# Transposing the normalised input with DMA transfers instead of TensorE and VectorE, in a linear-attention and feed-forward block

## The chip, the cores and the metric

The kernel runs on all 8 cores of one Trainium2 chip. Each core takes one of the 8 sequences of the batch, and no core exchanges data with another. Every core has five engines that run their own instruction streams: TensorE (PE, with its weight loads as PEld), VectorE (DVE), ScalarE (ACT), GpSimd (POOL) and SyncE (SP), and 16 DMA engines that serve the queues of SP and POOL. The metric is the device time of one execution on the slowest core, in microseconds. Profile times are counted from the first instruction of the profiled execution.

## The reference

One sequence is 4096 tokens of 1024 features. The block computes a gated attention with a running state, a squared-ReLU feed-forward network whose output is turned into a count of spikes, and multiplies the two:

```python
xn = layernorm(x)                                 # (4096, 1024) per core
q, k = phi(xn @ W_Q.T), phi(xn @ W_K.T)           # phi(u) = elu(u) + 1, 8 heads of 64
v    = xn @ W_V.T
gate = sigmoid(xn @ W_g_w.T + W_g_b)
S = g*S + outer(k_t, v_t); z = g*z + k_t          # per token, per head
s = ((S.T q_t) / (z.q_t + eps) * gate) @ W_O.T
h = square(relu(xn @ W_fc.T)); y = h @ W_proj.T   # 1024 -> 4096 -> 1024
spikes = 5 steps of a leaky threshold on y
out = x + s * silu(mean(spikes))
```

The projections contract over the 1024 features, so TensorE needs normalised x with the features on the partitions, while layernorm works with the tokens on the partitions. The transpose between the two is what is changed.

## The kernel before

A chunk is 128 tokens (`CH`), and two chunks (`ST`) make a superset, so a core has 32 chunks and 16 supersets. The program has two parts. In the first, for each superset, the chunks are normalised and transposed (`ln`), projected with wq, wk, wv and wg (`proj`), and each chunk is run through the attention (`attn`). The results, transposed x and the gated attention output, are stored in DRAM (`xr_s`, `yb_s`). In the second part, `ffn` loads them back per superset, runs both feed-forward products and the output product, and stores the result. During the first part POOL issues the loads of all weights, cast from f32 to bf16; those of `fc` and `pj` are needed only in the second part.

`ln(c)` takes a chunk in these steps. SP loads x into `XB[c % 2]` (512 KB). ACT reads it twice, once for the sum and once for the squares; both passes write their full-width output, which nobody uses, into `XN[c % 2]` (lines 418 and 423, recorded at the helper's line 377). POOL works out the scale and writes normalised x in bf16 into `XN[c % 2]` (line 431). TensorE transposes the eight 128x128 blocks of XN into PSUM bank 3 (`tps`, line 367), and VectorE copies them into `XR[s % 2]` (line 440), eight pieces of 128 columns with a step of 256. After a superset's second chunk, SP stores XR to `xr_s` (256 columns of each of 8 feature blocks, 512 KB).

`proj(s)` reads XR for all four projections. Query and key go through `phi`: ACT makes relu and exp of a PSUM bank into the tiles `E`, VectorE joins the two into `QF` or `KF` (line 479), and only then is the bank free; three banks go round (`pbank`). Value goes to `V65` by ACT, the gate to `TH` by ACT. `attn(c)` transposes K on TensorE into bank 3 (line 525, evacuated on line 527), makes scores (line 539, masked into `AT` on line 541), the chunk's output (line 556, divided on lines 559 to 565 into `YN`), the state's update (`SBD`, line 583), and transposes YN through bank 3 into `YB` (line 589).

No order is written by hand. `Prog.op` records every operation with its reads and writes, and `Prog.place` plays the program with an estimated duration for each engine operation, and for each DMA a time on its queue plus 2 us, and lists on each engine the ready operation of the lowest priority number. The engines run these lists strictly in order, and each operation waits for semaphores of what it depends on. A changed estimate or a removed operation thus changes the order on all engines. SP's list holds every transfer but the weight loads, and a transfer that must wait holds up all behind it.

In SP's and ACT's lists a tile is named with its buffer: XN_75 and XN_76 are the two XN buffers (of even and odd chunks), XB_73 and XB_74 the two XB, XR_77 and XR_78 the two XR.

Of the kernel before, what the change touches and what calls it, by code (L numbers as in the profile page):

```python
# [11 lines left out]
P = 128  # L12
D = 1024
# [4 lines left out]
CH = 128  # L18
ST = 2
TT = ST * CH  # L20
# [18 lines left out]
def t_act(n, ap=0):  # L39
    return 0.18 + n / 1200 + 0.09 * ap  # L40


def t_pool(n):
    return 0.2 + n * 0.00186


def t_mm(n, k=1):
    return k * (max(n, 150) / 2400 + 0.0025)
# [187 lines left out]
def build_program(T):  # L236
# [4 lines left out]
    pr = Prog()  # L241
# [107 lines left out]
    def bankr(i):  # L349
        return bank[i].at()  # L350

    def b16(i):
        return bank[i][:].bitcast(BF16)
# [10 lines left out]
    def tps(lst, r, w):  # L364
        def f(e):
            for (o, i) in lst:
                last = e.transpose(o, i, identb[:])  # L367
            return last
        return pr.op("PE", t_mm(P) * len(lst), f, list(r) + [identb.at()], w)
# [3 lines left out]
    def soon():  # L373
        return len(pr.ops) + late["n"]

    def act(dur, out, in_, func, r, w, **kw):
        return pr.op("ACT", dur, lambda e: e.activation(out, in_, func, **kw), r, w,  # L377
                     prio=soon())

    def vop(dur, f, r, w):  # L380
        return pr.op("DVE", dur, f, r, w, prio=soon())

    def gop(dur, f, r, w):
        return pr.op("POOL", dur, f, r, w)

    def dma(eng, dst, src, key, r, w, nbytes, cast=False, prio=None):
        rate = 300e3 if cast else 180e3
        lat = ("sw" if cast else "hw", nbytes / rate)
        return pr.op(eng, 1.0 if eng == "POOL" else 0.1,
                     lambda e: e.dma_start(out=dst, in_=src), r, w, key=key, lat=lat,  # L390
                     prio=prio)

    def dreg(name, i):
        return ("D" + name, i, i + 1, 0, P)

# [17 lines left out]
    def ln(c):  # L413
        xb, xn, st = XB[c % 2], XN[c % 2], stats[c % 2]
        s, cc = c // ST, c % ST
        xr = XR[s % 2]
        dma("SP", xb[:], x_d[c], f"xb{c % 2}", [dreg("x", c)], [xb.at()], P * D * 4)
        act(t_act(D) + 0.19, xn[:], xb[:], AF.Identity, [xb.at()], [xn.at(), st.at(0, 1)],
            accum_out=st[:, 0:1])
        gop(0.25, lambda e: e.tensor_scalar(out=st[:, 1:2], in0=st[:, 0:1], scalar1=-1.0 / D,  # L420
                                            scalar2=0.0, op0=ALU.mult, op1=ALU.add),
            [st.at(0, 1)], [st.at(1, 2)])
        act(t_act(D, 1) + 0.19, xn[:], xb[:], AF.Square, [xb.at(), st.at(1, 2)],
            [xn.at(), st.at(2, 3)], bias=st[:, 1:2], accum_out=st[:, 2:3])
        gop(0.25, lambda e: e.tensor_scalar(out=st[:, 3:4], in0=st[:, 2:3], scalar1=1.0 / D,
                                            scalar2=EPS_LN, op0=ALU.mult, op1=ALU.add),
            [st.at(2, 3)], [st.at(3, 4)])
        gop(1.0, lambda e: e.tensor_tensor(out=st[:, 4:5], in0=st[:, 3:4], in1=MHALF[:],  # L428
                                           op=ALU.pow),
            [st.at(3, 4), MHALF.at()], [st.at(4, 5)])  # L430
        gop(t_pool(D), lambda e: e.tensor_scalar(out=xn[:], in0=xb[:], scalar1=st[:, 1:2],  # L431
                                                 scalar2=st[:, 4:5], op0=ALU.add,
                                                 op1=ALU.mult),
            [xb.at(), st.at(1, 2), st.at(4, 5)], [xn.at()])
        tb = 3
        tps([(b16(tb)[:, k * P:(k + 1) * P], xn[:, k * P:(k + 1) * P]) for k in range(8)],
            [xn.at()], [bankr(tb)])
        xr3 = xr[:].rearrange("p (a b) -> p a b", b=TT)[:, :, cc * CH:(cc + 1) * CH]
        pt3 = b16(tb).rearrange("p (a b) -> p a b", b=P)
        vop(0.69, lambda e: e.tensor_copy(out=xr3, in_=pt3), [bankr(tb)],  # L440
            [xr.at(k * TT + cc * CH, k * TT + (cc + 1) * CH) for k in range(8)])
        if cc == ST - 1:
            dma("SP", xr_s[s], xr[:], f"xs{s % 2}", [xr.at()], [dreg("xr", s)], P * 8 * TT * 2)

# [58 lines left out]
    def attn(c):  # L503
# [89 lines left out]
        if cc == ST - 1:  # L593
            dma("SP", yb_s[s], yb[:], f"ys{s % 2}", [yb.at()], [dreg("yb", s)], P * 4 * TT * 2)
# [45 lines left out]
    for c in range(ST):  # L640
        ln(c)
# [6 lines left out]
    for s in range(nst):  # L648
        if s == 0:
            for c in range(ST, min(nch, 2 * ST)):  # L650
                ln(c)
        proj(s)
        if s == 0:
            wload_big(0, NFT)
            for j in range(0, 24, 2):
                wload(pj, pj_d, j * D, (j + 2) * D, f"pj{j}")
        for c in range((s + 2) * ST, min(nch, (s + 3) * ST)):
            ln(c)
        for cc in range(ST):
            attn(s * ST + cc)  # L660
# [144 lines left out]
```

How the kernel before makes its waits and increments, by code:

```python
        def run(e, name):  # L190
            for waits, o in progs[name]:
                held = None
                if waits and name != "PE" and o.key is None:
                    held = waits[0]
                    waits = waits[1:]
                for src, v in waits:
                    if src in dsem:
                        e.wait_ge(dsem[src], v * 16)
                    else:
                        e.wait_ge(sems[src], v)
                ins = o.fn(e)
                if held is not None:
                    src, v = held
                    ins.wait_op(dsem[src] if src in dsem else sems[src],
                                v * 16 if src in dsem else v, "sem-ge")
                if o.key is not None:
                    ins.then_inc(dsem[o.key], 16)
                else:
                    ins.then_inc(sems[name], 1)
            if name == "SP":
                for k in keys:
                    e.wait_ge(dsem[k], last[k] * 16)
```

## Time and profile before

| | us |
|---|---|
| median of three runs | 1368.79 (lowest 1367.91) |
| the profiled execution, its own time | 1367.02 |
| its span, slowest core | 1365.5 |
| spans of the eight cores | 1360.6 to 1365.5 |
| granted TensorE clock, mean of a core | 0.980 to 0.984 |

The profile is that of core 6. It has a first part up to about 398 us, the attention, and a second part of 16 nearly equal supersets of the feed-forward network. The first part itself has two stages: up to about 150 us the weight loads keep the DMA engines busy, after that a loop of one superset repeats. In the rows, a granted clock of 1.00 is the 2.4 GHz level of TensorE, and lower means are mixtures with 1.2 GHz.

### The profile page before, as it was taken

The page shows a single profiled execution, that of the slowest core. Times are in us where ns is not written, and L with a number is a line of the kernel's source. Part 1 is how long each engine was busy: PE and PEld are TensorE (multiplying, and loading weights), DVE is VectorE, ACT ScalarE, POOL GpSimd, SP SyncE. Part 2 cuts the span into 40 slices and gives each one's busy share as a digit, 9 for nine tenths or more (in the row PEclk, how much of TensorE's full clock was granted, in tenths as well). Part 3 has the DMA queues.
Part 4 walks back from the last instruction along what each step waited for, and adds up shares of the span by engine and source line. Part 5 has one row for each costly group of instructions (what it writes and reads, how often), then busy time and mean ns, then how long its engine had stood idle before and what let it go on. Part 6 is the DMA issues. An engine that isn't in the chain of part 4 may idle for free.

```text
span 1365.5 us, 22336 instructions; the slowest of 8 cores (1360.6 to 1365.5 us)
## 1 busy us (share of the span) xinstructions
PE 1264.1 (93%) x9474; PEld 869.3 (64%) x9474; DVE 667.6 (49%) x1101; ACT 399.7 (29%) x698; POOL 254.5 (19%) x303
## 2 busy tenths in 40 slices
PE   0767999999989999999999999999999999999993
PEld 0556677777766666666666666666666666666661
DVE  0245576667652626345362644626264462635535
ACT  2543566656321212122121222222222221212211
POOL 2633454344210101010110101101010110101011
PEclk9988999999999999999999999999999999999997
DMA  9999632222340112020111101021010201201010
GB/s 157 208 194 215 156 103 92 94 93 86 78 124 1 37 65 70 16 70 16 70 55 48 70 16 70 16 70 69 32 70 16 70 31 71 70 17 70 1 62 31
DMA packets 30054, 99.09 MB, mean 73 GB/s; under 512 B 4099, under 2 KB 4100, under 8 KB 29956
## 3 DMA queue, kind: packets, MB, share of 16 engines
q1 hardware_dynamic: 23908, 75.64, 15.9%
q0 software_dynamic: 6048, 22.02, 10.3%
q8 instruction: 76, 1.25, 0.4%
q14 instruction: 22, 0.18, 0.0%
HBM read 90.31 MB, written 29.36 MB: 88 GB/s over the span
## 4 chain that ended last, share of the span: by engine, by line
PE 85%; DMA 6%; DVE 4%; ACT 2%; POOL 1%; issue 1%; SPq 0%; POOLq 0%; DVEq 0%
PE pb L360 84%; DMA XB<-x_tok 6%; PE pb L367 1%; ACT XN L377 1%; DVE AC L723 1%; DVE YB L589 1%; DVE QF L479 1%; DVE K L527 1%; DVE AT L541 1%; POOL XN L431 1%; ACT E L377 0%; SPq L390 0%; DVE SBD L583 0%; POOL stats L428 0%; POOL QG L515 0%
## 5 line engine op out<-in xcount | busy, mean ns | idle before, releaser
L360 PE MATMUL pb<-XRF,fc_sb 128*128 128x256 bf16 x4096 | 527.5, 273 | 0.0
L360 PE MATMUL pb<-pj_sb,H 128*128 128x512 bf16 x2048 | 525.4, 379 | 0.6
L360 PEld LDWEIGHTS pb<-XRF,fc_sb 128*128 128x128 bf16 x4096 | 401.3, 98 | 149.3
L690 DVE TENSOR_TENSOR H<-RL,pb 128x512 bf16<-128x512 bf16 x256 | 175.3, 685 | 421.0 <-ACT RL L377 421.0
L377 ACT ACTIVATE RL<-pb 128x512 bf16<-128x512 f32 x256 | 152.9, 597 | 640.4 <-PE pb L360 640.4
L360 PEld LDWEIGHTS pb<-pj_sb,H 128*128 128x128 bf16 x2048 | 199.4, 98 | 146.1 <-issue 3.9
L740 POOL TENSOR_TENSOR OT<-OT,XO 128x512 f32<-128x512 f32 x64 | 93.6, 1483 | 875.7 <-DVE OT L737 875.7
L723 DVE SCALAR_TENSOR_TENSOR AC<-YS,AC 128x1024 bf16<-128x1024 f32 x128 | 170.3, 1346 | 0.0
L360 PE MATMUL pb<-XR,wk_sb 128*128 128x256 bf16 x512 | 68.5, 283 | 13.3 <-DVE DN L559 7.7
L360 PE MATMUL pb<-wo_sb,YBF 128*128 128x512 bf16 x256 | 64.6, 387 | 14.7 <-DVE OT L737 14.7
L360 PE MATMUL pb<-XR,wq_sb 128*128 128x256 bf16 x512 | 69.4, 285 | 1.6 <-DVE XR L440 1.0
L360 PE MATMUL pb<-wv_sb,XR 128*128 128x512 bf16 x256 | 64.2, 397 | 4.1 <-DVE QF L479 4.1
L360 PEld LDWEIGHTS pb<-XR,wk_sb 128*128 128x128 bf16 x512 | 49.5, 101 | 21.9 <-issue 15.2
L440 DVE COPY XR<-pb 128x1024 bf16<-128x1024 bf16 x32 | 22.0, 688 | 76.3 <-PE pb L367 76.0
L360 PE MATMUL pb<-XR,wg_sb 128*128 128x256 bf16 x512 | 58.9, 273 | 0.0
L360 PEld LDWEIGHTS pb<-XR,wq_sb 128*128 128x128 bf16 x512 | 48.7, 102 | 11.5 <-issue 2.0
L360 PEld LDWEIGHTS pb<-XR,wg_sb 128*128 128x128 bf16 x512 | 49.9, 98 | 8.9
L711 DVE COPY YS<-pb 128x512 f32<-128x512 f32 x32 | 20.6, 685 | 66.7 <-PE pb L360 66.7
L360 PEld LDWEIGHTS pb<-wo_sb,YBF 128*128 128x128 bf16 x256 | 25.3, 99 | 43.1 <-issue 17.1
L377 ACT ACTIVATE XN<-XB 128x1024 bf16<-128x1024 f32 x32 | 33.8, 1056 | 55.1 <-DMA XB<-x_tok 50.7
L727 DVE SCALAR_TENSOR_TENSOR GG<-TG,AC 128x1024 bf16<-128x1024 bf16 x32 | 39.1, 1225 | 20.4 <-ACT TG L377 20.4
L377 ACT ACTIVATE TG<-AC 128x1024 bf16<-128x1024 bf16 x32 | 33.7, 1053 | 48.7 <-DVE AC L723 48.6
(71 smaller groups left out, 869.2 us busy)
## 6 DMA issues: line engine op xcount, KB each, us to landing
XB<-x_tok SPq DMA_DIRECT2D x32, 512.0 KB, 4.3
XO<-x_tok SPq DMA_DIRECT2D x32, 512.0 KB, 4.9
out<-OT SPq DMA_DIRECT2D x32, 512.0 KB, 3.2
fc_sb<-fc POOLq DMA_DIRECT2D x16, 512.0 KB, 27.2
xr_s<-XR SPq DMA_DIRECT2D x16, 512.0 KB, 3.5
pj_sb<-pj POOLq DMA_DIRECT2D x16, 512.0 KB, 63.3
XRF<-xr_s SPq DMA_DIRECT2D x16, 512.0 KB, 3.2
yb_s<-YB SPq DMA_DIRECT2D x16, 256.0 KB, 2.1
```

Source lines behind the costliest of these rows:

```text
L360: last = e.matmul(o, l, rh, start=st, stop=sp, tile_position=tp)
L367: last = e.transpose(o, i, identb[:])
L377: return pr.op("ACT", dur, lambda e: e.activation(out, in_, func, **kw), r, w, prio=soon())
L431: gop(t_pool(D), lambda e: e.tensor_scalar(out=xn[:], in0=xb[:], scalar1=st[:, 1:2], scalar2=st[:, 4:5], op0=ALU.add, op1=ALU.mult), [xb.a ...
L440: vop(0.69, lambda e: e.tensor_copy(out=xr3, in_=pt3), [bankr(tb)], [xr.at(k * TT + cc * CH, k * TT + (cc + 1) * CH) for k in range(8)])
L479: vop(t_dve_psum(FH), lambda e, b=b, eb=eb, lo=lo, hi=hi: e.scalar_tensor_tensor(out=dst[:, lo:hi], in0=bank[b][:], scalar=0.0, in1=eb[:], ...
L527: vop(t_dve_psum(FH), lambda e: e.tensor_tensor(out=k2[:].rearrange("p (h w) -> p h w", w=DKH), in0=b16(tb)[:, 0:FH].rearrange("p (h w) -> ...
L690: vop(t_dve_psum(FH), lambda e: e.tensor_tensor(out=h2[:], in0=rl[:], in1=bank[b][:], op=ALU.mult), [rl.at(), bankr(b)], [h2.at()])
L711: vop(t_dve_psum(FH), lambda e, t=t, ys=ys: e.tensor_copy(out=ys[:, FH:D], in_=bank[t * 2 + 1][:]), [bankr(t * 2 + 1)], [ys.at(FH, D)])
L723: vop(t_dve_sb(D), lambda e, ys=ys, ac=ac, k=k: e.scalar_tensor_tensor(out=ac[:], in0=ys[:], scalar=THS[k], in1=ac[:], op0=ALU.is_gt, op1= ...
L727: vop(t_dve_sb(D), lambda e, ac=ac, tg=tg, gg=gg: e.scalar_tensor_tensor(out=gg[:], in0=tg[:], scalar=1.0, in1=ac[:], op0=ALU.add, op1=ALU ...
L740: gop(t_pool(FH), lambda e, ot=ot, xo=xo, lo=lo, hi=hi: e.tensor_tensor(out=ot[:, lo:hi], in0=ot[:, lo:hi], in1=xo[:, lo:hi], op=ALU.add), ...
```

## The change

The eight TensorE transposes and the VectorE copy of each chunk are removed. In their place SP issues one DMA with transposition, from `XN[c % 2]` straight into the chunk's columns of `XR[s % 2]`, both in SBUF. It has a semaphore per parity of the chunk (`xt0`, `xt1`). The planner takes 0.4 us for its issue on SP, and 1.75 us in the queue (262,144 bytes at 150 GB/s) plus the 2 us of every DMA. XN is now read by a transfer, and XR written by one.

```diff
+    def dmat(dst, src, key, r, w, nbytes):
+        return pr.op("SP", 0.4, lambda e: e.dma_start(out=dst, in_=src, transpose=True), r, w,
+                     key=key, lat=("hw", nbytes / 150e3))
@@ ln(c)
-        tb = 3
-        tps([(b16(tb)[:, k * P:(k + 1) * P], xn[:, k * P:(k + 1) * P]) for k in range(8)],
-            [xn.at()], [bankr(tb)])
         xr3 = xr[:].rearrange("p (a b) -> p a b", b=TT)[:, :, cc * CH:(cc + 1) * CH]
-        pt3 = b16(tb).rearrange("p (a b) -> p a b", b=P)
-        vop(0.69, lambda e: e.tensor_copy(out=xr3, in_=pt3), [bankr(tb)],
-            [xr.at(k * TT + cc * CH, k * TT + (cc + 1) * CH) for k in range(8)])
+        dmat(xr3, xn[:], f"xt{c % 2}", [xn.at()],
+             [xr.at(k * TT + cc * CH, k * TT + (cc + 1) * CH) for k in range(8)], P * D * 2)
```

On SP, at the start of the program, before the change (after the loads of the small constants):

```order
L390 DMA XB_73<-x_tok 128x1024
L390 DMA XB_74<-x_tok 128x1024
L390 DMA XB_73<-x_tok 128x1024
L390 DMA XB_74<-x_tok 128x1024
L390 DMA xr_s<-XR_77 128x2048
L390 DMA XB_73<-x_tok 128x1024
```

and after it, from the same row:

```order
L390 DMA XB_73<-x_tok 128x1024
L390 DMA XB_74<-x_tok 128x1024
L394 DMA_TRANSPOSE XR_77<-XN_75 128x8x128
L390 DMA XB_73<-x_tok 128x1024
L394 DMA_TRANSPOSE XR_77<-XN_76 128x8x128
L390 DMA XB_74<-x_tok 128x1024
L390 DMA xr_s<-XR_77 128x2048
L394 DMA_TRANSPOSE XR_78<-XN_75 128x8x128
L390 DMA XB_73<-x_tok 128x1024
```

Each transfer with transposition stands just ahead of the load that reuses its chunk's XB, and the one of the second chunk stands behind a load of x.

On ACT, in the repeating loop, before the change, from one superset's last gate (TH) to the exponentials of the next one's query (E):

```order
L377 ACTIVATE TH_87<-pb,bgh 128x256 x4
L377 ACTIVATE XN_75,stats_67<-XB_73 128x1024
L377 ACTIVATE XN_76,stats_68<-XB_74 128x1024
L377 ACTIVATE E_80<-pb 128x512
L377 ACTIVATE XN_75,stats_67<-XB_73,stats_67 128x1024
L377 ACTIVATE E_81<-E_80 128x512
L377 ACTIVATE XN_76,stats_68<-XB_74,stats_68 128x1024
L377 ACTIVATE E_82<-pb 128x512
L377 ACTIVATE E_79<-E_82 128x512
```

and after it, from the same place:

```order
L377 ACTIVATE TH_87<-pb,bgh 128x256 x4
L377 ACTIVATE E_80<-pb 128x512
L377 ACTIVATE E_81<-E_80 128x512
L377 ACTIVATE E_82<-pb 128x512
L377 ACTIVATE XN_75,stats_67<-XB_73 128x1024
L377 ACTIVATE E_79<-E_82 128x512
L377 ACTIVATE E_80<-pb 128x512
L377 ACTIVATE XN_75,stats_67<-XB_73,stats_67 128x1024
L377 ACTIVATE XN_76,stats_68<-XB_74 128x1024
L377 ACTIVATE E_81<-E_80 128x512
```

The first pass over the next even chunk, which writes into XN_75, moved behind three of the query's ACT operations and stands ahead of the fourth.

On TensorE, in the same loop, before the change, from the gate projection on:

```order
L360 MATMUL pb<-XR_78,wg_sb 128x256 x32
L367 MATMUL pb<-identb_sb,XN_75 128x128 x8
L360 MATMUL pb<-QF_84,KF_86 128x128 x8
L360 MATMUL pb<-XR_77,wq_sb 128x256 x8
L367 MATMUL pb<-identb_sb,XN_76 128x128 x8
L360 MATMUL pb<-XR_77,wq_sb 128x256 x8
L360 MATMUL pb<-SBD,QG_93 128x130
```

and after it:

```order
L360 MATMUL pb<-XR_78,wg_sb 128x256 x32
L367 MATMUL pb<-identb_sb,KF_86 128x128 x4
L360 MATMUL pb<-QF_84,KF_86 128x128 x8
L360 MATMUL pb<-XR_77,wq_sb 128x256 x24
L360 MATMUL pb<-SBD,QG_93 128x130
```

The two groups of eight are gone, K's transpose (KF) moved up to the front, and the chunk's output (SBD, QG) now comes behind 24 matmuls of the query instead of 16.

## Rows read from the trace of the kernel before

**Rows 1.** The page: busy time by engine, and the last chain by line.

```profile
PE 1264.1 (93%) x9474; PEld 869.3 (64%) x9474; DVE 667.6 (49%) x1101; ACT 399.7 (29%) x698; POOL 254.5 (19%) x303
PE pb L360 84%; DMA XB<-x_tok 6%; PE pb L367 1%; ACT XN L377 1%; DVE AC L723 1%; DVE YB L589 1%; DVE QF L479 1%; DVE K L527 1%; DVE AT L541 1%; POOL XN L431 1%; ACT E L377 0%; SPq L390 0%; DVE SBD L583 0%; POOL stats L428 0%; POOL QG L515 0%
```

**Rows 2.** Windows: length, busy per engine, granted clock, DMA share, GB/s.

```profile
50.00:150.00 100.00, 79.58 (x682) 58.65 (x683) 46.12 (x110) 47.84 (x89) 43.81 (x67) 0.85 1.03 203
150.00:360.00 210.00, 195.21 (x2040) 154.65 (x2039) 142.93 (x369) 123.10 (x228) 90.83 (x126) 1.00 0.31 98
400.00:1340.00 940.00, 939.39 (x6353) 620.46 (x6352) 432.73 (x525) 196.52 (x314) 88.55 (x60) 1.00 0.14 48
```

**Rows 3.** The chain in order of time, the loop: start, length, what.

```profile
162.93 5.22 PE pb L360 x40
168.15 0.45 PE pb L367 x8
...
169.91 0.45 PE pb L367 x8
...
182.76 5.22 PE pb L360 x40
...
361.21 5.22 PE pb L360 x40
```

**Rows 4.** Timeline of PE, one superset: start, length, what, wait and releaser.

```profile
208.19 0.40 PE L360 MATMUL pb<-QF,KF 64*128 64x128 bf16 x8
208.52 1.05 PE L360 MATMUL pb<-XR,wq_sb 128*128 128x256 bf16 x8
209.40 0.61 PE L367 MATMUL pb<-identb_sb,XN 128*128 128x128 bf16 x8
...
210.72 0.22 PE L360 MATMUL pb<-SBD,QG 128*128 128x130 bf16 x1
...
211.20 0.39 PE L367 MATMUL pb<-identb_sb,KF 128*128 128x128 bf16 x4
...
216.39 0.38 PE L367 MATMUL pb<-identb_sb,KF 128*128 128x128 bf16 x4 [0.42 <-DVE YB L589]
216.99 0.22 PE L360 MATMUL pb<-SBD,QG 128*128 128x130 bf16 x1 [0.22 <-DVE AT L541]
...
218.33 1.03 PE L360 MATMUL pb<-XR,wk_sb 128*128 128x256 bf16 x8 [0.70 <-DVE DN L559]
```

**Rows 5.** Costliest groups of the page: the copy into XR.

```profile
L440 DVE COPY XR<-pb 128x1024 bf16<-128x1024 bf16 x32 | 22.0, 688 | 76.3 <-PE pb L367 76.0
```

**Rows 6.** DMA issues from 200 to 225 us: count, size, us to landing.

```profile
XB<-x_tok SPq DMA_DIRECT2D x2, 512.0 KB, 3.7
yb_s<-YB SPq DMA_DIRECT2D x2, 256.0 KB, 2.0
```

**Rows 7.** ACT's E by tile: ns min/median/max, first and last start.

```profile
L377 ACT ACTIVATE E<-pb x64: 573/597/598, 45.6 to 377.6; 128x512 bf16<-128x512 f32 x64
```

**Rows 8.** Timeline of PE from 36.5 to 42 us.

```profile
37.59 1.01 PE L367 MATMUL pb<-identb_sb,XN 128*128 128x128 bf16 x8 [3.21 <-POOL XN L431]
```

**Rows 9.** DMA issues of SP from 33 to 144 us.

```profile
XB<-x_tok SPq DMA_DIRECT2D x12, 512.0 KB, 11.2
xr_s<-XR SPq DMA_DIRECT2D x5, 512.0 KB, 15.1
yb_s<-YB SPq DMA_DIRECT2D x3, 256.0 KB, 11.3
```

**Rows 10.** Timeline of SP's queue from 121 to 124 us.

```profile
121.36 0.33 SPq L390 DMA_DIRECT2D XB<-x_tok  x1
123.02 0.33 SPq L390 DMA_DIRECT2D xr_s<-XR  x1
```

**Rows 11.** DMA issues of the same stretch.

```profile
XB<-x_tok SPq DMA_DIRECT2D x1, 512.0 KB, 14.1
xr_s<-XR SPq DMA_DIRECT2D x1, 512.0 KB, 16.7
```

## The prediction

> **What bounds the kernel now.** I read the page's busy times and its last chain first. TensorE is busy 93% of the span, and its L360 matmuls alone are 84% of the chain; the loads of x (XB) are 6%, the transposes of L367 1% [rows 1]. The share is a mean over stages, so the second view is the table of windows [rows 2]. From 400 to 1340 us TensorE is busy 939 of 940 us. That is the feed-forward part; the change touches nothing there. From 150 to 360 us TensorE is busy 195 of 210 us at the full clock and the DMA engines have 31% to do. From 50 to 150 us TensorE is busy only 80 of 100 us at a mixed clock of 0.85, and the DMA share is 1.03, that is all they have. So there are two stages to cost, a loop bound by TensorE and a start bound by transfers.
>
> Third, the chain in order of time gives the loop's period: the row of 40 matmuls stands at 162.93, 182.76 and last at 361.21, ten periods of 19.83 [rows 3]. In each the transposes stand on the chain twice with 0.45, so 0.90 us. Fourth, TensorE's timeline in one period shows its only waits, all for VectorE: 0.42, 0.22 and 0.70, together 1.34 [rows 4].
>
> **The loop, part by part.** *Removed from TensorE:* 2 x 0.45 = 0.90 us a period on the engine that sets the end. *Removed from VectorE:* two copies of 0.688 [rows 5]. VectorE has 143 of 210 us to do [rows 2], so this counts only through TensorE's three waits. At best all three go, 0.90 + 1.34 = 2.24 a period. But the copies come right behind the groups of transposes, the second of them at 209.40, while the waits stand seven us later, at 216.39 to 218.33, behind operations of VectorE that the change leaves [rows 4]. I therefore take a value close to the sure part: 1.0 us a period. Ten periods give 10 us; the bounds are 9.0 and 22.4.
>
> *Added:* two transfers a period, of 256 KB each. Nothing in this trace transposes by DMA, so its time to landing has to be bounded. The nearest row by size and queue is the store of YB: 256 KB out of SBUF in 2.0 us [rows 6]. A load of x has twice the bytes and takes 3.7. But the transposing transfer moves 1024 pieces of 128 columns (256 bytes), where YB's store has rows of 2 KB, so 2.0 is the lower bound and 3.7 is no upper one. I take about 4. On the DMA engines, with 31% to do, there is room.
>
> *What a late landing would delay.* The transfer itself has plenty of time: it is issued when `proj` of superset s has read XR, and XR is wanted again a whole period later. XN is the tighter buffer. ACT's first pass over the next even chunk writes into XN, so it waits until the transfer has read it, and in ACT's new order this pass stands ahead of an exponential of the query; behind that come QF on VectorE, the bank that it frees, and TensorE. How much time is there? The transfer of the even chunk can go out when the gate's matmuls end. From there to the pass, TensorE does K's transpose (0.39 by its row), the scores (208.19 to 208.52: 0.33), 24 matmuls of wq at 0.88 for eight (208.52 to 209.40), one chunk's output (210.72 to 211.20: 0.48), scores again (0.33), and the last eight (0.88): 5.05 us [rows 4]. ACT's relu of 0.60 comes on top [rows 7]: 5.6 us. A landing of 4 is inside this, so I cost the added transfers at nothing in the loop. The cover is 1.6 us thick. Each us beyond 5.6 costs up to one us a period, ten in all, since ACT, VectorE and TensorE follow each other behind it.
>
> *SP's queue.* SP issues in order. The store of XR waits for both landings, and behind it stand the load of x into XB_73, YB's store and the load into XB_74. In the loop these loads have a period of 19 us for 3.7 us of transfer, so a wait of some 4 us is hidden.
>
> **The start.** Here the transfer is on the path at once. Projection can begin when the second chunk is transposed, at 37.59 + 1.01 [rows 8], and copied, 0.69 on: 39.3. In the new order the second chunk's transfer is issued where the transposes began, at 37.6, and stands in the queue behind a load of x. Under the weight loads, a load takes 11.2 us to land (median of 12), and the first of them goes out where that stretch begins, at 33 [rows 9]. It is in by 44, and the transfer follows it. At the earliest that is 45.5, a delay of 6 us; the latest I allow is 37.6 + 11.2 = 48.8, or 9.5. I take 6.
>
> After that, the question is whether the queue has room. Two transfers issued at 121.36 and 123.02 [rows 10] land 14.1 and 16.7 us later [rows 11], at 135.5 and 139.7: under load the queue passes one transfer per 4.2 us. From 33 to 144 us it carries 12 + 5 + 3 = 20 transfers [rows 9], 84 of 111 us, so 27 are free. Ten transposing transfers fall into this stretch, one for each load of x but the last two. At a half slot each (half the bytes) they need 21 us, which fits; at a full slot (YB's store with half the bytes lands no sooner than a load, 11.3 against 11.2) 42, which leaves 15 over. One row speaks for each, the bytes for the half and YB's landing for the whole, so I take the middle: 31.5, of which 4.5 are over. With the 6 of the beginning the start costs 10. Bounds: 0, if the other waits for x swallow it, and 9 + 15 = 24.
>
> **The sum.** The profiled execution took 1367.0 (span 1365.5 and 1.5 around it). 1367.0 - 10 + 10 = 1367. The median of the runs is 1.8 higher, so 1369 for it. The loop wins and the start gives it back: 2% is 27 us, and that is about what can be told from no change here. Bounds of the hidden case: 1367 - 22 + 0 + 2 = 1347, and 1367 - 9 + 24 + 2 = 1384.
>
> **The rivals.**
>
> *A. The landing is too late for XN (slower).* Place: ACT's first pass into XN in the loop. For it: the pieces of 256 bytes, an eighth of YB's rows, and that ACT, VectorE and TensorE stand in series behind the pass. Against it: 69% of the DMA engines' time is free in the loop. If the transfer lands after 11.2 us, as a load does under the weights [rows 9], a period grows by 11.2 - 5.6 = 5.6, ten by 56, and the time is 1369 + 56 = 1425. It eats the loop's gain at a landing of 6.6 us, and passes 2% over the median at 5.6 + (1396 - 1369)/10 = 8.3. The Trainium skill has a rule that speaks for this: "VectorE: DVE Perf Modes", in "The three transpose paths", gives 1309 ns for one 128x128 bf16 block by DMA against 390 ns by TensorE, and advises TensorE where a PSUM destination is OK. If eight blocks went one after another at that figure, a landing would be an estimated 10.5 us and the time about 1418. The rows here differ from its TensorE figure, eight transposes in 0.45 us in a running stream; no run so far shows the DMA figure. Another page, "Advanced Engine Details and Errata", "X-Bar Transpose (TRN2)", says that such transfers are as fast as regular ones, which would be the forecast.
>
> *B. The start pays more (slower).* Place: SP's queue under the weight loads. For it: DMA share 1.03, and that small pieces may take turns with the weights' packets one by one. Against it: 27 us of the queue are free, and TensorE waits there anyway. Two slots for each transfer, 84 us less the 27, give 57 + 6 in place of 10, and the time is 1369 + 53 = 1422; one slot gives 1380. In between, 1400. It passes 2% when each transfer takes 5.8 us of the queue (27 free, 31 over, shared by ten).
>
> *C. The waits for VectorE go too and the start costs nothing (faster).* 1347. For it: VectorE loses 1.4 us a period. It can't reach 1341, 2% under the median, without a gain outside these rows.
>
> *D. Nothing is gained,* because TensorE only waits longer in the new order, for VectorE: 1369 + 10 = 1379. It is part of the forecast's range.
>
> **How the numbers follow.** Forecast with D, 1350 to 1384: 0.54. A: 0.25, of which three quarters are over 1396. B: 0.16, of which six tenths are. C: 0.05, of which a third would be under 1341. Slower: 0.19 + 0.10 = 0.29. Faster: 0.02. Within 2%: 0.69. The range from 1347 to 1419 leaves out the upper half of A (0.12), the top of B (0.03) and a bit of C (0.02). The likeliest case by itself lies between 1350 and 1384.
>
> **What would show it.** L367 with XN and L440 must be gone from TensorE and VectorE, and DMA_TRANSPOSE stand 32 times in SP's issues. *Landing:* its median from 160 to 350 us, under 5.6 for the forecast, over 8.3 for A. *Loop:* the period in the chain, 18.8 for the forecast; over 20 with an ACT wait "XN <- DMA XR" (or that transfer's name) for A. *Start:* the first wq matmul at 45 to 46, and the loop's beginning near 150; B would have it at 170 or later, with transfers of x over 15 us. *Second part:* 16 supersets of the same length as before; another length there would overturn the whole picture. The forecast is wrong if SP is held for several us by each such issue, which no row of before can exclude (its other issues take 0.33 [rows 10]); this would act like A, as both transfers of a period and the store follow each other on SP.

## The result, and the profile after

The change makes the kernel slower: 1397.68 us (median; 1397.2 to 1399.71) beside 1366.85 to 1368.79 before, a ratio of 1.0221 with a 95% interval of 1.0203 to 1.0238. The forecast was 1369, with a range from 1347 to 1419. The profiled execution took 1397.2, with a span of 1395.7 on core 4, against 1365.5 before. So 30 us have to be found. All times here leave out runs in which half of the chip's cores had a lower granted clock, and a single time is that of one run.

The page says first what changed in kind. These are its rows of busy times and of packets, and the chain by line, of after:

```profile
PE 1242.1 (89%) x9218; PEld 852.9 (61%) x9218; DVE 647.4 (46%) x1069; ACT 397.9 (29%) x698; POOL 253.5 (18%) x303
...
DMA packets 63843, 107.44 MB, mean 77 GB/s; under 512 B 37891, under 2 KB 37892, under 8 KB 63748
...
PE pb L360 86%; DMA XR<-XN 5%; DMA XB<-x_tok 2%; DVE YB L589 1%; DVE QF L479 1%; DVE AC L723 1%; PE pb L367 1%; DVE SBD L583 0%; DMA XRF<-xr_s 0%; SPq L390 0%; ACT XN L377 0%; POOL XN L435 0%; POOL fc_sb L390 0%; DVE K L527 0%; ACT E L377 0%
```

The row of packets of before:

```profile
DMA packets 30054, 99.09 MB, mean 73 GB/s; under 512 B 4099, under 2 KB 4100, under 8 KB 29956
```

TensorE does 22 us less than in [rows 1] and VectorE 20 us less, so the work did go. But the number of packets has more than doubled, from 30054 to 63843, for 8% more bytes. The 33789 new ones are 1056 for each of the 32 new transfers: the 1024 pieces of 256 bytes and 32 others. And a new entry, DMA XR<-XN (a wait for a transposing transfer), has 5% of the chain, some 75 us. The windows tell where it sits (length, busy time per engine, clock, DMA share, GB/s; the third is shifted by 30 us against that of [rows 2]):

```profile
50.00:150.00 100.00, 37.51 (x298) 27.33 (x299) 16.00 (x38) 25.54 (x47) 26.55 (x43) 0.77 0.95 170
150.00:360.00 210.00, 199.63 (x1987) 157.03 (x1987) 134.93 (x358) 133.14 (x251) 98.34 (x141) 0.99 0.54 139
430.00:1370.00 940.00, 939.37 (x6353) 620.43 (x6352) 433.27 (x526) 196.78 (x314) 88.49 (x60) 1.00 0.14 48
```

The feed-forward part is as before to 0.02 us of 940. In the loop TensorE is busier (199.6 against 195.2 in 210 us). The loss is all in the start, where TensorE now does 37.5 of 100 us instead of 79.6. The chain in order of time (start, length, what) shows it as two single transfers, and then the regular loop:

```profile
37.51 26.40 DMA XR<-XN
64.26 8.13 PE pb L360 x48
78.02 48.68 DMA XR<-XN
127.05 4.86 PE pb L360 x24
...
226.21 6.83 PE pb L360 x80
...
244.75 6.83 PE pb L360 x80
...
263.29 6.83 PE pb L360 x80
...
374.50 6.83 PE pb L360 x80
```

The second chunk of superset 0 takes 26 us to be transposed, that of superset 1 49 us; in both TensorE stands still. After that a period is (374.50 - 226.21)/8 = 18.54 us, against 19.83 in [rows 3]. To follow the 30 us, here are the starts of the supersets (first wq matmul in TensorE's timeline) and of the feed-forward part (first fc matmul):

| | s0 | s1 | s2 | s3 | s4 | s15 | fc |
|---|---|---|---|---|---|---|---|
| before | 39.6 | 62.9 | 85.7 | 119.1 | 149.0 | 366.9 | 393.1 |
| after | 64.3 | 127.1 | 152.1 | 170.8 | 189.3 | 394.8 | 422.4 |
| difference | +24.7 | +64.2 | +66.4 | +51.7 | +40.3 | +27.9 | +29.3 |

Superset 4 is 40 us late, and eleven periods then win 12.4 us back. From superset 2 on the delay shrinks, since by then the loads of x land in 5 to 6 us, while before they took 10 to 14 us up to 141 us.

Of the new line itself the view by source has this, with ns min/median/max of one issue on SP, and us to landing:

```profile
L394 SPq DMA_TRANSPOSE XR<-XN x32: 1232/1258/20808, 33.3 to 376.4; - x32
...
DMA to landing us min/median/max: 3.2/3.7/48.7
```

and the DMA issues of the loop, from 150 to 380 us (count, KB where known, median us to landing):

```profile
XB<-x_tok SPq DMA_DIRECT2D x24, 512.0 KB, 4.3
...
XR<-XN SPq DMA_TRANSPOSE x26, 3.5
```

With room on the DMA engines the transfer lands in 3.5 us; the four that are issued in the start, before 80 us, take 26 to 49. The cause stands in the packets of the two queues. Where both have work all the time, their packets come in pairs. After, from 80 to 100 us (queue: packets, MB, share of the time of 16 engines; q0 carries the weights, q1 is SP's):

```profile
q0 software_dynamic: 893, 3.26, 92.9%
q1 hardware_dynamic: 895, 0.49, 12.0%
```

and before, from 100 to 120 us:

```profile
q0 software_dynamic: 647, 2.36, 74.7%
q1 hardware_dynamic: 575, 1.85, 27.6%
```

Both queues have about as many packets, then and now (before, from 110 to 140 us, where SP's queue is never empty, it is 943 to 944): the engines take one from each in turn. Cut into steps of 0.36 us, the window of after has in no step counts that differ by more than 4; from 82 to 82.36 us they are 18 and 18, from 90 to 90.36 us 13 and 13, about one for each of the 16 engines. Before, SP's packet had some 3.2 KB, and so its queue had 1.85 of 4.2 MB; now it has 0.55 KB, and the queue gets 0.49 of 3.8 MB. A weight packet takes 0.929 x 320 / 893 = 0.33 us of a DMA engine, and a pair comes by every 20 / (895/16) = 0.36 us. A packet of SP's takes 0.120 x 320 / 895 = 0.04 us of an engine, but it waits for a weight packet each time.

SP's timeline of the start (start, length of the issue, what) shows what stands behind what:

```profile
33.29 1.76 SPq L394 DMA_TRANSPOSE XR<-XN  x1
35.10 0.59 SPq L390 DMA_DIRECT2D XB<-x_tok  x1
37.51 20.77 SPq L394 DMA_TRANSPOSE XR<-XN  x1
58.33 0.71 SPq L390 DMA_DIRECT2D XB<-x_tok  x1
...
68.99 1.91 SPq L394 DMA_TRANSPOSE XR<-XN  x1
70.94 0.90 SPq L390 DMA_DIRECT2D XB<-x_tok  x1
78.02 20.81 SPq L394 DMA_TRANSPOSE XR<-XN  x1
98.87 0.89 SPq L390 DMA_DIRECT2D XB<-x_tok  x1
```

The second transpose of a superset stands behind the first and a load: 64 pieces for each of the 16 engines, 8 packets of the load, 64 pieces again. The load behind it is issued 21 us late as well, because SP itself is held for 20.8 us by the issue.

### The profile page after: what moved, and what is told of

Read it like the earlier page. It is cut to its first block, busy times and chain, and to the rows that moved or that the text cites. A ratio compares the mean times of both kernels' runs of the same rounds, so it can differ in the third digit from the quotient of the medians.

```text
span 1395.7 us, 21822 instructions; the slowest of 8 cores (1389.9 to 1395.7 us)
## 1 busy us (share of the span) xinstructions
PE 1242.1 (89%) x9218; PEld 852.9 (61%) x9218; DVE 647.4 (46%) x1069; ACT 397.9 (29%) x698; POOL 253.5 (18%) x303
## 2 busy tenths in 40 slices
DMA packets 63843, 107.44 MB, mean 77 GB/s; under 512 B 37891, under 2 KB 37892, under 8 KB 63748
## 3 DMA queue, kind: packets, MB, share of 16 engines
q1 hardware_dynamic: 57700, 84.03, 20.2%
## 4 chain that ended last, share of the span: by engine, by line
PE 86%; DMA 8%; DVE 3%; issue 1%; ACT 1%; POOL 1%; SPq 0%; POOLq 0%; DVEq 0%
PE pb L360 86%; DMA XR<-XN 5%; DMA XB<-x_tok 2%; DVE YB L589 1%; DVE QF L479 1%; DVE AC L723 1%; PE pb L367 1%; DVE SBD L583 0%; DMA XRF<-xr_s 0%; SPq L390 0%; ACT XN L377 0%; POOL XN L435 0%; POOL fc_sb L390 0%; DVE K L527 0%; ACT E L377 0%
## 5 line engine op out<-in xcount | busy, mean ns | idle before, releaser
L377 ACT ACTIVATE RL<-pb 128x512 bf16<-128x512 f32 x256 | 153.2, 598 | 642.7 <-PE pb L360 642.7
L360 PE MATMUL pb<-XR,wk_sb 128*128 128x256 bf16 x512 | 61.4, 272 | 4.9 <-DVE QF L479 4.9
L360 PE MATMUL pb<-wv_sb,XR 128*128 128x512 bf16 x256 | 60.0, 379 | 1.3 <-DVE KF L479 1.3
L479 DVE SCALAR_TENSOR_TENSOR QF<-pb,E 128x512 bf16<-128x512 f32 x32 | 21.6, 674 | 84.2 <-ACT E L377 84.2
L377 ACT ACTIVATE E<-pb 128x512 bf16<-128x512 f32 x64 | 37.9, 592 | 75.2 <-PE pb L360 75.2
L360 PEld LDWEIGHTS pb<-XR,wg_sb 128*128 128x128 bf16 x512 | 49.9, 98 | 9.2 <-issue 0.2
L527 DVE TENSOR_TENSOR K<-pb,KGC 128x512 bf16<-128x512 bf16 x32 | 22.0, 688 | 63.7 <-PE pb L367 63.4
```

The costliest lines, as they stand in the source:

```text
L360: last = e.matmul(o, l, rh, start=st, stop=sp, tile_position=tp)
L479: vop(t_dve_psum(FH), lambda e, b=b, eb=eb, lo=lo, hi=hi: e.scalar_tensor_tensor(out=dst[:, lo:hi], in0=bank[b][:], scalar=0.0, in1=eb[:], ...
L527: vop(t_dve_psum(FH), lambda e: e.tensor_tensor(out=k2[:].rearrange("p (h w) -> p h w", w=DKH), in0=b16(tb)[:, 0:FH].rearrange("p (h w) -> ...
```

## The experiments

Three theories were set against each other first. *P*: the number of packets, which alternate with the weights' packets. *T*: the transposition itself, which is slow, or holds SP, while other transfers run. *B*: the bytes that the change adds (8.4 MB in all). In all experiments but one a plain copy stands in for the transposing transfer, with the same source, target and queue; XR then holds normalised x untransposed, and the time is to be read as that of a kernel whose transposition is left out. No kernel but the changed one was measured with the real transposing transfer.

### The same pieces without transposition

```diff
-        return pr.op("SP", 0.4, lambda e: e.dma_start(out=dst, in_=src, transpose=True), r, w,
+        return pr.op("SP", 0.4, lambda e: e.dma_start(out=dst, in_=src.rearrange("p (a b) -> p a b", b=P)), r, w,
```

> Each transposing transfer is replaced by a plain copy of the same bytes between the same tiles, in 1024 pieces of 256 bytes; the transposition is left out, so the output is not the reference's. The order on all engines is that of the changed kernel. Theory P (the number of packets, 64 on each DMA engine, taking turns with the weights' packets): landing of the second copy about 26 us, first wq matmul near 64, time about 1398. Rival T (transposing is what is slow under load): landing about 11 us, first wq matmul near 48, time 1360 to 1372.

Measured: 1396.35 us, where after has 1397.68; superset 4 at 190.4, the feed-forward part at 423.1. The copy in 256-byte pieces costs what the transposition costs, to 1.3 us. Its landings (min/median/max), all by the view of its line:

```profile
DMA to landing us min/median/max: 3.0/3.5/51.1
```

and in its window from 80 to 100 us the queues alternate as in after, to a packet or two:

```profile
q0 software_dynamic: 895, 3.27, 93.9%
q1 hardware_dynamic: 897, 0.45, 11.4%
```

It also clears SP's long issue. Its SP timeline from 34 us:

```profile
36.95 0.74 SPq L394 DMA_DIRECT2D XR<-XN  x1
37.74 20.21 SPq L390 DMA_DIRECT2D XB<-x_tok  x1
```

Here the transfer's own issue takes 0.74 us, and the 20 us fall on the load behind it. So SP is held behind a queue that has not been worked off, by a plain load as well. T falls.

### The same bytes in rows of 2 KB

```diff
-        dmat(xr3, xn[:], f"xt{c % 2}", [xn.at()],
+        dmat(xr[:, cc * D:(cc + 1) * D], xn[:], f"xt{c % 2}", [xn.at()],
```

with `in_=src` in the helper, so that a transfer has 128 rows of 2 KB, 8 packets for each engine.

> Each transposing transfer is replaced by a plain copy of the same 256 KB in 128 rows of 2 KB; the transposition and the right places in XR are left out, so the output is not the reference's. Order as in the changed kernel. Theory P (packets): 8 packets on each DMA engine, landing about 10 us under the weight loads, first wq matmul near 48, time 1360 to 1372. Rival B (bytes on full DMA engines): landing as in the changed kernel, 26 us, time about 1398.

Measured: 1369.11; landings 2.3/3.0/15.4; superset 4 at 161.6. As many bytes as in the copy before, an eighth of the packets, and 27 us less. B falls, and the loss follows the packets.

### A size in between

Pieces of 512 bytes, 32 packets for each engine. The diff is that of the first copy with `b=2 * P`, and a target of four pieces with a step of 512 columns.

> Plain copies of the same 256 KB in 512 pieces of 512 bytes (transposition and right places left out). Theory P: 32 packets on an engine, so half the waiting: the second copy lands in 13 to 16 us, first wq matmul near 52, time 1372 to 1384, between the 2 KB copies (1369) and the 256-byte copies (1396). Rival: a step between pieces under 512 bytes and others, then landing near the 2 KB case (about 12 us) and time about 1369.

Measured: 1383.94, superset 4 at 177.4. The time is at the upper edge of what was expected; the landing was not 13 to 16 us but 29.2 and 24.4 for the second copies of supersets 0 and 1, in the chain:

```profile
37.92 29.25 DMA XR<-XN
67.52 7.98 PE pb L360 x48
81.12 24.37 DMA XR<-XN
```

The expectation counted one copy; in the queue stand two and a load.

### Smaller packets of the weights

```diff
-        dma("POOL", buf[:, lo:hi], src[:, lo:hi], key, [], [buf.at(lo, hi)],
-            (hi - lo) * P * 4, cast=True)
+        for i in range(2):
+            m, n = lo + i * (hi - lo) // 2, lo + (i + 1) * (hi - lo) // 2
+            dma("POOL", buf[:, m:n], src[:, m:n], f"{key}_{i}", [], [buf.at(m, n)],
+                (n - m) * P * 4, cast=True)
```

beside the 256-byte copies: each weight load comes as two of half the width, with twice as many packets of half the size.

> The plain copy in 256-byte pieces stands in for the transposing transfer in all chunks (transposition left out), and each weight load is split in two of half the columns: the same weight bytes in twice as many packets of half the size. Theory P (packets take turns one by one): each of a copy's 64 packets on an engine waits half as long, the second copy lands in 13 to 16 us instead of 26.6, first wq matmul near 52, time 1372 to 1384. Rival B (the copy's share of bytes or of the engines' time counts): landing stays near 26, time about 1397.

Measured: 1395.2, where 1372 to 1384 was expected, and 1.2 us under the copy without the split; after's four runs alone span 2.5. The packets still alternate, now in pairs of 0.21 us instead of 0.34 to 0.36 (window from 38 to 50 us, 12 x 16 / 910):

```profile
q0 software_dynamic: 889, 1.61, 84.7%
q1 hardware_dynamic: 910, 0.71, 24.5%
```

and the second copies of supersets 0 and 1 land in 22 and 21 us instead of 27 and 51. But that of superset 2 now falls under the weights too (the chain):

```profile
31.64 22.29 DMA XR<-XN
...
66.74 20.90 DMA XR<-XN
...
114.04 32.09 DMA XR<-XN
146.37 5.62 PE pb L360 x28
```

Superset 4 starts at 184.7 and the feed-forward part at 418.5, 5.8 and 4.6 us earlier than with whole weights. So the pairs became shorter, but the expected gain did not come. Where it went, the starts show: superset 1 begins 40 us earlier than with whole weights (88.0 against 128.2), superset 2 only 7 (146.4 against 153.2). Between them SP's queue has nothing to do for a while: from 100 to 110 us it has no packet at all, because the copies of superset 2 wait for the projections of superset 1 and what ACT and POOL do behind them, and are issued at 111 and 114. There they still fall under the weights and the second takes 32 us. With whole weights they are issued at 143 and 148, when the weights have just ended (their last packet of the start is at 138.3), and take 3.0 and 4.6. Of the 4.6 us that are left, 3 are lost in the last superset of the second part (87.5 us from its first fc matmul to the end, against 84.4); why, I leave open.

### What the loop and the start are worth apart

The first twelve chunks go the way of the kernel before, the other twenty are copied:

```diff
+        if c < 12:
+            tb = 3
+            tps([(b16(tb)[:, k * P:(k + 1) * P], xn[:, k * P:(k + 1) * P]) for k in range(8)],
+                [xn.at()], [bankr(tb)])
...
+        else:
+            dmat(xr3, xn[:], f"xt{c % 2}", [xn.at()],
```

> The first 12 chunks are transposed as before, by TensorE and VectorE; for the other 20 the plain copy in 1024 pieces of 256 bytes stands in for the transposing transfer (their transposition is left out). Theory P (the whole loss is made by transfers under the weight loads, the loop gains 1.3 us a period): first wq matmul near 40, loop of 18.5, feed-forward part from about 387 instead of 399, time 1354 to 1360. Rival N (the engines' new order costs something by itself, also in the start): time 1366 or more.

Measured: 1355.9 to 1357.2, a ratio of 0.9912 (0.9889 to 0.9934): 12 us under before. Superset 4 starts at 148.7, before at 149.0, and from superset 5 on the period is 18.5. And the reverse, with the condition `c >= 12`, so that the first twelve are copied and the loop is that of before:

> The reverse of f1: the plain copy in 256-byte pieces for the first 12 chunks (transposition left out), TensorE and VectorE for the other 20. Theory P: the start of the changed kernel (superset 4 near 190 instead of 149) and the loop of before (19.8), feed-forward part near 434, time 1405 to 1412. If the loss were spread over the loop too, under 1400.

Measured: 1409.9; superset 4 at 190.4, and from superset 5 on 19.83 a period. So the start alone costs 41 us (1409.9 less the 1368.8 of before), the loop alone brings 12, and the two add up to the 29 to 30 that the change cost.

### Taking the weights out of the way

If the cause is the weights' queue, the change must win once that queue is thin. The 28 loads of `fc` and `pj`, which only the second part needs, are spread over the first part, two for each superset, each held back by naming the XR of its superset among its reads:

```diff
+        for n in range(2 * s, min(28, 2 * s + 2)):
+            wload_late(n, [XR[s % 2].at()])
```

in place of the loads at superset 0. First with the transposes of the kernel before, by TensorE:

> The kernel before, transposes on TensorE, but the 28 loads of fc and pj are no longer all issued at the start: two for each superset, each reading the superset's XR as far as the planner knows, so that they come behind its transposes. If the start is bound by the queue under the weight loads also without the change, loads of x land in about 4 us from 40 us on, the loop of 19.8 begins with superset 0, the feed-forward part begins near 369 instead of 399, time 1335 to 1345. If the start is bound by something else (ACT's order, TensorE's clock), it stays above 1355.

Measured: 1337.9 to 1339.4, a ratio of 0.9784 (0.9755 to 0.9812). Nothing is left out here, and it is faster than both kernels, than before by 2.2%. The expectation was right in the time, not in the way: loads of x land in 6.4 us, not about 4, and the period of 19.83 holds from superset 3 on, not from superset 0. The feed-forward part begins at 362.8, against 393.1 before (the expectations count it from 399, a later matmul). Its loads of x from 33 to 150 us:

```profile
XB<-x_tok SPq DMA_DIRECT2D x16, 512.0 KB, 6.4
```

That is 6.4 us against 11.2 in [rows 9], and superset 4 at 116.7 against 149.0. Then with the 256-byte copies:

> The loads of fc and pj are spread, two for each superset behind its transfers, as in f4; and the plain copy in 256-byte pieces stands in for the transposing transfer in all chunks (transposition left out). Theory P (the copies lose only where they take turns with weight packets): copies land in 3 to 6 us from 40 us on, the loop is 18.5 to 19 from superset 1 or 2 on, feed-forward part from 345 to 352 (f4: 363), time 1320 to 1330. If the copies are slow in the start for another reason, or meet the spread weights often, time is 1340 or more.

Measured: 1326.4 to 1327.7, a ratio of 0.9695 (0.9673 to 0.9717), another 11 us less. From 33 to 150 us, where they had taken up to 51 us, the copies now land in 3.6 at the median:

```profile
XB<-x_tok SPq DMA_DIRECT2D x15, 512.0 KB, 5.4
...
XR<-XN SPq DMA_DIRECT2D x14, 256.0 KB, 3.6
```

All supersets but the last follow each other in 18.5 to 18.8 us (the last, behind two copies of 10 us, in 22.8). So the pieces are no burden by themselves. What makes them one is a second queue that is never empty.

### One rule for the landings

One count fits the copies. The last of a superset's two copies lands when the packets of both copies and of the load between them have gone through, one for each weight packet. Per engine and with the measured time of a pair:

| pieces | packets in the queue | time of a pair, us | product, us | measured landing, superset 1 | second copy alone: its packets x pair, us | measured, from the load's landing to the copy's |
|---|---|---|---|---|---|---|
| 256 B (after, first copy, first 12 by copy) | 64 + 8 + 64 | 0.36 | 49 | 48.7, 51.1, 49.9 | 23.0 | 23.2, 23.2, 23.3 |
| 512 B | 32 + 8 + 32 | 0.36 | 26 | 24.4 | 11.5 | 11.5 |
| 2 KB | 8 + 8 + 8 | 0.36 | 9 | 9.5 | 2.9 | 4.0 |
| 256 B, weights halved | 64 + 8 + 64 | 0.21 | 29 | 20.9 (superset 2: 32.1) | 13.4 | 19.3 (superset 2: 12.5) |

The product counts from the time at which the first of the two starts to move, the landing from the issue of the second, which comes 8 to 13 us later in the first three rows. That 49 stands beside 48.7 is therefore partly chance. The last two columns are the better test: they count only the second copy's own packets, from the moment at which the load ahead of it has landed. They agree in the first two rows; in the third, 1 us is left. With halved weights superset 2 agrees and superset 1 does not: there the first copy and the load had landed by 68 us, beside a thin weights' queue, and the copy's own 64 packets took half as long again as the count gives, for which no run shows the reason. In superset 0 of after the 26 us are less than 49 because the weights' queue ran thin: from 50 to 62 us it has 421 packets where SP's has 1138.

## Why the prediction was wrong, though its range held

The measured 1397.68 lies in the range from 1347 to 1419, but that says little for the forecast, and is in part luck. The forecast's own bounds ended at 1384. The range was drawn up to 1419 for the rivals, and most of the chance there (0.25, against 0.16 for B) lay on rival A, whose late landing in the loop did not come. A time within 2% of before had a chance of 0.69, and the kernel became 2.2% slower.

**What bounds the kernel** held: two stages, and a second part that the change doesn't touch (939.39 of 940 us busy before, 939.37 after).

**The loop, 10 us over ten periods**, was right, and a little low. A period fell by 1.29 us, not 1.0; from superset 4 to superset 14 the starts give 12.8 us. TensorE's three waits for VectorE (on YB, AT and DN) are gone, and two others stand there, together shorter (timeline of PE, superset from 189.34 to 207.94):

```profile
196.81 0.22 PE L360 MATMUL pb<-SBD,QG 128*128 128x130 bf16 x1 [0.69 <-DVE SBD L583]
...
198.15 1.91 PE L360 MATMUL pb<-XR,wk_sb 128*128 128x256 bf16 x16 [0.35 <-DVE QF L479]
```

That is 1.04 instead of 1.34. With the 0.90 of the transposes that makes 1.20 of the 1.29. The choice near the lower bound, because the copies lie seven us ahead of the waits, was the right one.

**The landing in the loop**, taken at 4, was 3.5, inside the margin of 5.6; among the waits of the loop there is none of ACT for XR or XN. So *rival A* did not come. Its figure from the Trainium skill, 1309 ns for a 128x128 block ("VectorE: DVE Perf Modes", "The three transpose paths"), would have given an estimated 10.5 us for eight blocks in a row; this trace has eight in 3.5. The other page of the Trainium skill ("Advanced Engine Details and Errata", "X-Bar Transpose (TRN2)", as fast as regular transfers) agrees with the runs, if "regular" means a copy in the same pieces: 3.5 and 3.5 in the loop, 48.7 and 51.1 under the weights. Against a copy in rows of 2 KB it does not: that lands in 2.5 in the loop (160 to 340 us) and in at most 15.4 under the weights.

**The start, 10 us with an upper bound of 24**, is the step that failed. It measured 40.3 us at superset 4. The path was right (SP's queue under the weight loads), but two terms of it were mis-sized. The delay of the first projection was taken as 6 us: one load ahead, then the transfer. It was 24.7. And the queue was priced at one transfer per 4.2 us, a transposing transfer at half of such a slot to a whole one; but two transposes and a load took some 49 us. The row for a better price was there and was read for the wrong thing. In [rows 9] YB's store with 256 KB lands no sooner than a load with 512 KB, 11.3 against 11.2. I read it as a vote for a full slot. Both have 128 rows, so both have 128 packets: it says that this queue passes packets, not bytes. With 1024 pieces a transfer has eight times as many, and by the measured pairs takes 64 x 0.36 = 23 us of the queue, not 2.1 to 4.2. The queue table of before (647 packets against 575, above) says the same, and was not read. The upper bound of 24 rested on the same slot and was no bound.

The copies in rows of 2 KB show that the rest of the sum was sound. They have the 128 packets for which the slot was taken, and there the start costs 12.6 us (superset 4 at 161.6 against 149.0), the loop runs at 18.5, and the time is 1369.11, where the forecast was 1369.

**Rival B** named the mechanism ("small pieces may take turns with the weights' packets one by one") and a price of 1400, with a chance of 0.16; the time was 1397.7. The price is near by luck: it stands between one slot of 4.2 us and two for each of ten transfers, while four transfers fell under the weights, at some 23 us of the queue each. Its signs came too: the loop's beginning later than 170 (189.3), and loads of x over 15 us (17.3, median from 33 to 150 us). Its objection, that 27 us of the queue are free, counted in the same slots. The two copies in small and in large pieces show that it was the packets; the chance was too low because the slot was mis-sized.

**SP held for several us by each issue** was named as what would make the forecast wrong. An issue took 1.26 at the median, and 20.8 twice, but the copy with the same loss has its hold of 20.2 and 20.1 us on the loads behind. The hold goes with the queue that is not worked off, not with the transposing issue, though it does delay the next load of x.

## What to carry over

Price a transfer by its packets, not its bytes, where another queue always has packets waiting, as the weights' has here: packets for each DMA engine, those ahead of it in its queue included, times the time in which one packet of each queue passes; the profile's packets by queue, in the very window where the transfer will run, give that time. A transposition by DMA is worth its TensorE and VectorE time where the other queues are thin (12 us in this loop) and a loss under a stream of large loads (41 us here; both measured with copies in the same pieces), so keep the old path for the chunks of the start, or move loads that are needed late out of the start, which is worth 30 us here by itself.

## What the runs showed of the hardware that I had not expected

- The two queues, where both had work, shared the DMA engines one packet each, at all sizes of packets seen here: 562 to 567, 895 to 893, 907 to 906 (SP's to the weights') in three windows of after, 897 to 895 in the copy, 910 to 889 with half-size weight packets. The queue with the larger packets got the bytes: 3.26 of 3.75 MB.
- One 128x1024 bf16 transfer with transposition inside SBUF is 1024 packets of 256 bytes (and 32 more), lands in 3.5 us at the median of the loop, as a copy in the same pieces does, and its issue holds SP for 1.26 us, that of the copy for 0.60.
- SP was held by a queue that was not worked off: it stood 20 to 21 us in one issue, of a transposing transfer in after, of a plain load of x in the copy.
